# The tridiagonal reduction step rewritten, with small operands in a PSUM bank, and another order of the leaf operations

## What was changed

The reflector x - s e is formed explicitly, and one product of TensorE with it gives both scalars (against y and against the column) that two products gave before; the product of x with y moves behind it and is read only where the tridiagonal entries are made. Seven operations with a scalar read through a pointer and the GpSimd helpers (`x_factor`, `gam`, `gr`, the corrected column) become two-operand operations on VectorE. The nine results of a step that only VectorE reads, and a copy of the unit columns and of 1/s, lie in bank 5 of PSUM, as do seven operands of the leaf, so that most two-operand operations have one operand in PSUM and one in SBUF. The row broadcasts become transposes. Leaf operations move: three and then two of them now stand ahead of the step's first operation.

```diff
-SCHEDULE = (("Lk X2", "S", "rS", "A1", "Ln dp", "", "", "c", "cL c2", "Lmax e2", "t3 rE", "dlt"),
-            ("", "", "", "", "den", "", "", "rden", "ns", "o", "nf f o2", "thr X1 rc2"))
-LATE = ("Lk", "X2")
+SCHEDULE = (("rc2 X1 Lk", "X2", "S", "rS A1", "", "Ln dp", "", "", "c", "cL c2", "e2 Lmax", "t3 rE"),
+            ("dlt", "", "", "", "", "", "", "den", "rden", "ns", "nf f o", "thr o2"))
+LATE = ("rc2", "X1", "Lk", "X2")
...
+            RX = bank[6], bank[1]
+            dv, cv, xy = bank[4][:, 0:STEPS], bank[4][:, 128:128 + STEPS], bank[7][:, 128:128 + STEPS]
+            unitP, SB = bank[5][:, 0:N - 1], bank[5][:, 128:128 + STEPS]
+            def held(i, k, n):
+                return bank[5][0:n, 256 + 2 * i + k % 2:257 + 2 * i + k % 2]
...
+            Ln, cL, X1, Lk = (bank[5][0:1, 288 + 16 * i:288 + 16 * i + LEAF] for i in range(4))
+            rS, rE, rden = (bank[5][0:1, 352 + i:353 + i] for i in range(3))
...  the step on VectorE
+                sgh, ca, es, um, gv, pd, tg, xk, mq = (held(q, k, m) for q in range(9))
                 leaf_part(k, 0)
+                leaf_part(k, 1)
+                leaf_part(k, 2)
                 dve.wait_ge(s_sq, k + 1)
-                ch.mark(TS(sgh[0:m, c], DX[0:m, 2:3], 0.0, 0.5, ALU.is_lt, ALU.subtract))
+                ch.mark(TS(sgh, DX[0:m, 3:4], 0.0, 0.5, ALU.is_lt, ALU.subtract))
                 if k > 0:
+                    ch.mark(TT(ca, x_(k - 1, m), DX[0:m, 2:3], ALU.mult))
+                ch.mark(STT(out=SG[0:m, c], in0=sq[0:m, c], scalar=1e-9, in1=sgh, op0=ALU.max, op1=ALU.mult))
                 dve.wait_ge(s_qg, k)
+                    ch.mark(TT(cb[0:m, c], qg[0:m, k - 1:k], DX[0:m, 0:1], ALU.mult))
+                ch.mark(TT(es, SG[0:m, c], unitP[0:m, c], ALU.mult))
+                    ch.mark(TT(cc[0:m, c], cb[0:m, c], ca, ALU.add))
+                TT(F[0:m, 4 * k + 5:4 * k + 6], x_(k, m), es, ALU.subtract).then_inc(s_rf, 1)
+                    dve.wait_ge(s_mq, k)
+                    dve.wait_ge(s_colp, k)
+                    TT(YC[0:m, k, 1:2], colp[0:m, c], held(8, k - 1, m), ALU.subtract).then_inc(s_col, 1)
                 dve.wait_ge(s_ax, k + 1)
-                ... av, SG, yv (the first and the last with a pointer scalar)
-                ch.mark(TT(v1[0:m, c], DX[0:m, 2:3], SG[0:m, c], ALU.subtract))
-                dve.reciprocal(SB[0:m, c], SG[0:m, c]).then_inc(s_sb, 1)
-                dve.reciprocal(rv[0:m, c], v1[0:m, c]).then_inc(s_rv, 1)
+                    TT(YC[0:m, k, 0:1], AX_[0:m, 0:1], cc[0:m, c], ALU.subtract).then_inc(s_y, 1)
+                ch.mark(dve.reciprocal(SB[0:m, c], SG[0:m, c]))
+                ch.mark(TT(nv[0:m, c], SG[0:m, c], DX[0:m, 3:4], ALU.subtract))
-                ch.mark(TT(um[0:m, c], yv[0:m, c], SB[0:m, c], ALU.mult))
+                ch.mark(TT(um, YC[0:m, k, 0:1], SB[0:m, c], ALU.mult))
+                ch.mark(dve.reciprocal(rn[0:m, c], nv[0:m, c]))
-                ... dm, nw (pointer scalar), F = dm * rv
+                ch.mark(TT(pd, um, YC[0:m, k, 1:2], ALU.subtract))
+                ch.mark(TT(gv, rn[0:m, c], SB[0:m, c], ALU.mult))
+                TT(p_(k, n), pd[0:n], rn[0:n, c], ALU.mult).then_inc(s_pg, 1)
+                ch.mark(TT(xg[0:n, c], x_(k, n), gv[0:n], ALU.mult))
+                ch.mark(TT(xms[0:n, c], xg[0:n, c], SB[0:n, c], ALU.mult))
                 dve.wait_ge(s_dy, k + 1)
-                ... x, q1 (both with a pointer scalar), q2, k2, qg (pointer scalar)
+                STT(out=x_(k + 1, n), in0=xms[0:n, c], scalar=dv[0:n, c], in1=um[0:n],
+                    op0=ALU.mult, op1=ALU.subtract, reverse1=True).then_inc(s_x, 1)
+                ch.mark(STT(out=t2[0:n, c], in0=SG[0:n, c], scalar=cv[0:n, c], in1=dv[0:n, c],
+                            op0=ALU.mult, op1=ALU.subtract, reverse1=True))
+                ch.mark(TT(tg[0:n], t2[0:n, c], gv[0:n], ALU.mult))
+                ch.mark(TT(xk[0:n], xg[0:n, c], tg[0:n], ALU.mult))
+                TT(qg[0:n, c], p_(k, n), xk[0:n], ALU.subtract).then_inc(s_qg, 1)
+                    TT(mq[0:n], qg[0:n, c], RX[k % 2][0:n, n - 1:n], ALU.mult).then_inc(s_mq, 1)
...  GpSimd
-                    pool.tensor_tensor(cols[0:n, k + 1:k + 2], colp[0:n, k + 1:k + 2], RXS[0:n, par, n - 1:n],
-                                       ALU.subtract).then_inc(s_col, 1)
-                    x_factor(k + 1)
-                pool.tensor_tensor(gam[0:m, c], SB[0:m, c], rv[0:m, c], ALU.mult).then_inc(s_gr, 1)
-                pool.tensor_tensor(gr[0:m, c], gam[0:m, c], rv[0:m, c], ALU.mult).then_inc(s_gr, 1)
...  ScalarE: the copy of the p rows of the step before now stands ahead of the root
+                act.wait_ge(s_dx, k + 1)
+                act.activation(sq[0:m, c], bank[3][0:m, 4:5], ACT.Sqrt, scale=4.0).then_inc(s_sq, 1)
...  TensorE
-                mm(bank[0][0:n, 0:n], spread(F[0:n, 3 * k + 4:3 * k + 5], n), ident[0:n, 0:n], ...)
+                pe.transpose(bank[0][0:n, 0:n], spread(F[0:n, 4 * k + 6:4 * k + 7], n), ident[0:n, 0:n])
-                mm(RX[k % 2][0:n, 0:n], spread(F[0:n, 3 * k + 3:3 * k + 4], n), ident[0:n, 0:n], ...)
+                pe.transpose(RX[k % 2][0:n, 0:n], spread(F[0:n, 4 * k + 4:4 * k + 5], n), ident[0:n, 0:n])
-                mm(bank[4][0:m, k:k + 129:128], spread(yv[0:m, k:k + 1], m), F[0:m, 3 * k + 2:3 * k + 4], ...)
-                mm(bank[5][0:m, k:k + 1], spread(cols[0:m, k:k + 1] ..., m), ident[0:m, m - 1:m], ...)
+                mm(bank[4][0:m, k:k + 129:128], spread(F[0:m, 4 * k + 5:4 * k + 6], m), YC[0:m, k, :], ...)
+                mm(bank[7][0:1, 128 + k:129 + k], x_k, YC[0:m, k, 0:1], ...)
```

More of the change, by code:

```diff
@@ L141, in gnn_block @@
         LQ = sb("LQ", P, 2 * N)
-        F = sb("F", P, 3 * (STEPS + 2) + 1)
-        av = sb("av", P, STEPS)
+        F = sb("F", P, 4 * (STEPS + 2) + 1)
         RXS = sb("RXS", P, 2, N)
         RPS = sb("RPS", P, 2, N)
-        yv = sb("yv", P, STEPS)
+        YC = sb("YC", P, STEPS, 2)
         sq = sb("sq", P, STEPS)
-        sgh = sb("sgh", P, STEPS)
         SG = sb("SG", P, STEPS)
[L152 to L157, removed]
+        cb = sb("cb", P, STEPS)
+        xg = sb("xg", P, STEPS)
+        cc = sb("cc", P, STEPS)
+        nv = sb("nv", P, STEPS)
+        rn = sb("rn", P, STEPS)
+        t2 = sb("t2", P, STEPS)
         xms = sb("xms", P, STEPS)
         colp = sb("colp", P, STEPS)
[L160 to L166, removed]
         qg = sb("qg", P, STEPS)
@@ L259, in gnn_block @@
         s_ax = sem("x_products")
+        s_rf = sem("reflector_ready")
+        s_mq = sem("column_product_ready")
         s_y = sem("y_ready")
         s_dy = sem("y_dots")
[L262 to L267, removed]
         s_colp = sem("column_half_updated")
@@ L271, in gnn_block @@
         s_qg = sem("q_ready")
+        s_xy = sem("x_with_y_ready")
         s_row = sem("update_rows")
@@ L432, in _ @@
             ch.mark(dve.memset(U[:, :], 0.0))
-            for zeros in (TR[:, :], XB[:, :, :], LR[:, :], REC[:, :, :], RW[:, :, :], PK[:, :, :], lf[:, :], SB[:, :], F[:, :]):
+            for zeros in (TR[:, :], XB[:, :, :], LR[:, :], REC[:, :, :], RW[:, :, :], PK[:, :, :], lf[:, :], bank[5][:, :], F[:, :]):
                 ch.mark(dve.memset(zeros, 0.0))
@@ L436, in _ @@
             A = A0[0:N, :]
-            unit = F[:, 2:2 + 3 * (STEPS + 1)].rearrange("p (k g) -> p k g", g=3)[0:N, :, 0]
+            unit = F[:, 3:3 + 4 * (STEPS + 1)].rearrange("p (k g) -> p k g", g=4)[0:N, :, 0]
             dve.wait_ge(s_adj, 32)
             ch.mark(dve.tensor_copy(unit, ident[0:N, 0:N - 1][:, ::-1]))
+            ch.mark(dve.tensor_copy(bank[5][0:N, 0:N - 1], ident[0:N, 0:N - 1][:, ::-1]))
             ch.mark(dve.tensor_reduce(col[0:N, 0:1], A, AX, ALU.add))
@@ L464, in _, with p_ @@
             ch.wait()
-            dve.tensor_copy(F[0:N - 1, 3:4], A1[0:N - 1, N - 1:N]).then_inc(s_x, 1)
+            ch.mark(dve.tensor_copy(YC[0:N - 1, 0, 1:2], A1[0:N - 1, N - 2:N - 1]))
+            dve.tensor_copy(F[0:N - 1, 4:5], A1[0:N - 1, N - 1:N]).then_inc(s_x, 1)
             DX, AX_ = bank[3], bank[7]
-            y1, xy, r11 = bank[4][:, 0:STEPS], bank[4][:, 128:128 + STEPS], bank[5][:, 0:STEPS]
+            RX = bank[6], bank[1]
[3 more added lines that the diff above has]
+                return bank[5][0:n, 256 + 2 * i + k % 2:257 + 2 * i + k % 2]
             def x_(k, n):
-                return F[0:n, 3 * k + 3:3 * k + 4]
+                return F[0:n, 4 * k + 4:4 * k + 5]
+            def p_(k, n):
+                return F[0:n, 4 * k + 6:4 * k + 7]
             lo, w, wk, t0, t1 = (bi[:, i:i + 1] for i in range(5))
@@ L684, in twisted @@
                 ch.link(STT(out=lam, in0=bi[:, 12:13], scalar=t1, in1=lam, op0=ALU.mult, op1=ALU.add))
-            (S, Lmax, base, A1_, rS, dp, e2, t3, rE, d_l, dlt, sd, d_m, dd, root, den, rden, ns, lmin, e2s) = (
+            (S, Lmax, base, A1_, _, dp, e2, t3, _, d_l, dlt, sd, d_m, dd, root, den, _, ns, lmin, e2s) = (
```

(138 more changed lines are left out.)

## What the kernel has to compute

```python
h = relu(layernorm(x))                          # x: (128, 120, 512)
degv = A.sum(0) + A.sum(1) - diag(A)            # A: (120, 120), the graph
Ln = dinv[:, None] * (diag(degv) - A) * dinv    # dinv = degv ** -0.5
_, U = eigh(Ln)                                 # all eigenvectors of a 120 x 120 matrix
agg = einsum('vn,bvd->bnd', U, h)
out = relu(agg @ W1 + b1) @ W2 + b2
...                                             # a non-local attention block over 'out' gives z
result = x + einsum('bnv,bvd->bnd', U, z) + z   # U taken as [n, v]
```

## The kernel as it stood

| | |
|---|---|
| time, median of 3 runs | 766.26 us (766.25 to 766.43) |
| the profiled execution: span of the slowest core | 764.3 us (cores: 761.7 to 764.3) |
| busy, share of the span | DVE 91%, PE 52%, PEld 41%, POOL 37%, ACT 32% |
| DVE instructions | 4984, 693.3 us |
| chain that ended last, by engine | DVE 51%, issue 22%, PE 20%, ACT 3% |

### One profiled run, no edit

One profiled execution on the slowest core, in us unless ns is written; L12 is line 12 of the kernel. 1 busy time (PEld: TensorE's weight loads), 2 busy tenths in 40 slices (PEclk: granted clock), 3 DMA queues, 4 the chain that ended last, 5 costly groups with the idle time before them and its releaser, 6 DMA issues.

```text
span 764.3 us, 14224 instructions; the slowest of 8 cores (761.7 to 764.3 us)
## 1 busy us (share of the span) xinstructions
PE 393.8 (52%) x2444; PEld 314.7 (41%) x2444; DVE 693.3 (91%) x4984; ACT 246.2 (32%) x965; POOL 280.2 (37%) x1166
## 2 busy tenths in 40 slices
PE   4882047776655544333225316620000179999996
PEld 3772046665544433222113215410000058877873
DVE  6788999999999999999998999999999848888883
ACT  1220023333333343334332219920000034454552
POOL 2551035655555555555552003320000014434432
PEclk9999999999999999999999999975555569999999
DMA  4000000000000000000000003300000001122111
GB/s 87 1 2 0 0 2 1 2 2 1 3 2 0 3 1 3 2 1 3 2 1 2 13 0 91 105 1 0 0 0 0 0 1 52 53 56 75 52 53 52
DMA packets 9406, 13.88 MB, mean 18 GB/s; under 512 B 2666, under 2 KB 3298, under 8 KB 9315
## 3 DMA queue, kind: packets, MB, share of 16 engines
q1 hardware_dynamic: 9315, 12.97, 6.3%
HBM read 9.03 MB, written 3.93 MB: 17 GB/s over the span
## 4 chain that ended last, share of the span: by engine, by line
DVE 51%; issue 22%; PE 20%; ACT 3%; DMA 2%; POOL 1%; DVEq 0%; POOLq 0%; ACTq 0%; SPq 0%
PE bank L1913 9%; DVE yv L873 3%; DVE F L906 2%; DVE dm L894 2%; DMA xin<-in_x_dram 2%; DVE av L864 2%; DVE F L901 2%; DVE sgh L857 2%; PE bank L1978 2%; DVE q L911 2%; DVE nw L898 2%; DVE lf L695 2%; DVE k L920 1%; DVE rv L882 1%; DVE qg L925 1%
## 5 line engine op out<-in xcount | busy, mean ns | idle before, releaser
L1405 ACT ACTIVATE sq<-bank 119x1 f32<-119x1 f32 (+58 forms) x118 | 19.5, 166 | 269.2 <-PE bank L1780 269.2
L1788 PE MATMUL bank<-F,yv 119*119 119x2 f32 (+58 forms) x236 | 42.8, 250 | 107.0 <-DVE yv L873 106.9
L1788 PEld LDWEIGHTS bank<-F,yv 119*119 119x119 f32 (+58 forms) x236 | 32.5, 192 | 128.2 <-DVE yv L873 128.1
L1760 PE MATMUL bank<-C,F 118*118 118x118 f32 (+58 forms) x236 | 53.5, 322 | 44.7 <-DVE F L901 44.5
L1699 POOL TENSOR_TENSOR outL<-outA,outH 121x512 fp32r<-121x512 f32 x16 | 20.7, 1291 | 135.4 <-DVE outH L424 135.4
L1599 POOL TENSOR_TENSOR colp<-LQ,RPS 118x1 f32<-118x1 f32 (+58 forms) x117 | 21.8, 187 | 110.5 <-ACT RPS L1367 110.5
L1760 PEld LDWEIGHTS bank<-C,F 118*118 118x118 f32 (+58 forms) x236 | 32.2, 191 | 54.8 <-DVE F L901 54.7
L1685 POOL TENSOR_TENSOR prn<-pr,rsum 128x512 f32<-128x512 f32 x32 | 33.2, 1057 | 55.9 <-DVE rsum L1315 55.9
L1768 PE MATMUL bank<-C,F 118*118 118x118 f32 (+58 forms) x236 | 51.4, 313 | 0.0
L1878 PE MATMUL bank<-C,ev 120*120 120x120 f32 x1 | 0.5, 456 | 86.2 <-DVE bi L971 86.2
L1784 PE MATMUL bank<-F,LQ 119*119 119x1 f32 (+58 forms) x236 | 40.5, 240 | 0.0
(11 more groups left out here) (552 smaller groups left out, 1824.2 us busy)
## 6 DMA issues: line engine op xcount, KB each, us to landing
xin<-in_x_dram SPq DMA_DIRECT2D x16, 240.0 KB, 2.9
xres<-in_x_dram SPq DMA_DIRECT2D x16, 240.0 KB, 3.0
out_dram<-res SPq DMA_DIRECT2D x16, 240.0 KB, 2.7
w_sb<-in_L_gnn_W_dram SPq DMA_DIRECT2D x2, 256.0 KB
C<-consts_dram SPq DMA_DIRECT2D x1, 326.0 KB, 4.3
gwb<-in_L_gnn_g_w_dram SPq DMA_DIRECT2D x1, 60.0 KB
thb<-in_L_gnn_th_w_dram SPq DMA_DIRECT2D x1, 60.0 KB
phb<-in_L_gnn_ph_w_dram SPq DMA_DIRECT2D x1, 60.0 KB
```

What stands on the lines that cost most here:

```text
L1760: mm(bank[0][0:n, 0:n], spread(F[0:n, 3 * k + 4:3 * k + 5], n), ident[0:n, 0:n], start=True, stop=True).then_inc(s_row, 1)
L1788: mm(bank[4][0:m, k:k + 129:128], spread(yv[0:m, k:k + 1], m), F[0:m, 3 * k + 2:3 * k + 4], start=True, stop=True).then_inc(s_dy, 1)
```

## Expected

VectorE was taken to bound the 48 leaf pairs: 0.64 us more issue time less 0.37 us of stalls, net +13 us; early and last steps -6 us; 766.3 + 13 - 6 = 773 us, between 749 and 792.

## Measured

New time over old: 1.0921, so slower.

The changed kernel takes 836.94 us (median of 4 runs, 836.46 to 837.33) against 766.25 us: a ratio of 1.0921, 95% interval 1.0906 to 1.0937. That is 70.7 us slower.

The account below looks back on a forecast made before the run.

Parts of the forecast that it names:

- the issue time: Leaf steps: the new instruction mix adds 0.64 us per pair of issue time on VectorE, the engine that sets the end.
- the term that it set against it: Leaf steps: against the added issue time, recovered stalls on VectorE give back about 0.37 us per pair.
- VectorE bounds the steps with a leaf: In the 96 steps with a leaf sweep (48 pairs), VectorE bounds the kernel; a pair took 6.01 us.
- 16 more instructions per pair, fewer with a scalar read through a pointer: Leaf steps: a step's own VectorE instructions go from 16 to 24, 1.48 to 1.80 us; 0.64 us more per pair.
- The waits in a pair, some 0.55 us, would shrink by 0.37 us: Second half of a leaf pair: some 0.55 us of its 3.38 us is waiting, of which about 0.37 us is recovered.
- Spreading the leaf operations would fill the waits: Leaf pairs: spreading leaf operations, with the dropped waits on GpSimd and pivot dot, recovers about 0.37 us per pair.
- Dropping the wait on GpSimd would help: Leaf pairs: no longer waiting on GpSimd is part of the about 0.37 us recovered per pair.
- 6 us less ahead of the leaf: The 16 steps before the leaf, bound by a TensorE, GpSimd and VectorE chain: 0.35 us less each, -6 us with last steps.
- The way to the other side: Leaf pairs: PSUM results sooner or mixed operands 0.01 us shorter remove all stalls; pair 5.75 us, kernel 748 us; faster: chance 0.35.

## Review

### Why the direction was right and the size wrong

The forecast was slower, 773 us, with 792 us as the upper bound; it took 836.94 us. The main cause is that the new step is a longer chain of VectorE operations that each await the result just made: with the same instructions but those results not awaited, the kernel took 790.42 us, 46.5 us less. The eight extra instructions per step make up the rest: with eight left out as well it took 763.35 us, a further 27.1 us less, about the time of the kernel before (766.3 us). The two shares hold in this order of removal: with the waits gone, the instructions that went had partly filled other waits.

The direction came out right through the issue time, which the forecast had right; the term that it set against it had the wrong sign.

- **VectorE bounds the steps with a leaf.** Right. 64.8 us of the loss lie between steps 16 and 112, in 48 pairs of steps that grew from about 6.0 to 7.4 us, and there VectorE is hardly ever idle for another engine.
- **16 more instructions per pair, fewer with a scalar read through a pointer (six in a step before, not seven as the section on the change has it, and two after): 0.64 us of issue time.** Right as a sum: summed over the traces the least issue time of a pair rises from 5.22 to 5.83 us, 0.61 us. The sum took 0.13 us for an operation with a pointer scalar, where its own row shows 0.14 us; over many pairs the least is 0.128 us.
- **The waits in a pair, some 0.55 us, would shrink by 0.37 us.** This is the step that failed. They rose by 0.84 us, from 0.71 to 1.55 us. The forecast saw that the second half of a pair waits on its own results, but let the waits only shrink, and priced each new operation at its 0.07 us of issue, with no wait of its own. But many of the new operations read a result made just ahead: `gv`, `xg`, `xms`, x is such a row, and so is `t2`, `tg`, `xk`, `qg`, `mq`. Such a link costs about 0.18 us from start to start where no independent operation stands between, and the step had replaced products that GpSimd made on the side by links of its own. The links should have been counted in the diff: each wait on `ch` for the operation just marked is one.
- **Spreading the leaf operations would fill the waits.** The opposite: with the old table of slots put back alone the kernel took 827.32 us, 9.6 us less. The new table leaves the middle of the second step empty, where its links are.
- **Dropping the wait on GpSimd would help.** It did not, as far as one run can tell: with three products put back on GpSimd the kernel took 847.36 us, 10.4 us more than the changed kernel, so on VectorE they are the cheaper ones as this step is built; but the chain through them to x is nearly as long there (0.87 us against 0.97 us).
- **6 us less ahead of the leaf.** These steps take 3.10 us in the mean against 3.12 us: one term of the saving came, and another ate it. From x to the next step's first operation it went from 1.29 to 1.11 us (means of fourteen steps): TensorE starts the dots of x 0.37 us behind the start of x, not 0.62 us, with 118 matmuls for the p rows in place of 236 (which of the edits did it was not tested alone). From the first operation to x, VectorE's longer chain took 2.00 us and not 1.87 us. The first operation starts 0.03 us behind the end of ScalarE's root, so the path through TensorE and the root still closes the loop there. The forecast left VectorE's longer chain out of these steps. The steps past the leaf became 3 us slower in all, with the same 24 operations in each.
- **The way to the other side: results in PSUM come sooner, or mixed operands issue faster.** The bank helps, but not by what this way needed: with all these operands in SBUF the kernel took 847.29 us, so the bank is worth 10.4 us, most of it where VectorE and GpSimd work at the same time. It removed no link: from `xg` to `xms` it is 0.167 us with the bank and 0.174 us without (first halves of pairs).

On the waits the Trainium skill, page "VectorE: DVE Perf Modes", section "The DRAIN you can't avoid", says that a semaphore after each operation costs nothing over one at the end, measured with eight copies that took 13.88 us. Here, with operations of one element per partition, it does not hold: from `xg` to `xms` it is 0.17 us from start to start in the changed kernel, and 0.06 us in the one that doesn't await the result. The same section says that a next operation that isn't held starts earlier; the trace agrees (starts 0.07 us apart, durations of 0.14 us).

### What to carry to other kernels

On an engine that works through columns of one element per partition, count two things in a diff: the instructions, and the links where one awaits the result just ahead; here a link cost 0.11 us on top of the 0.07 us. Rewriting operations with pointer scalars into more, simpler ones cost time here because the new ones form a chain with too little independent work between its links. Before operations are moved to the busiest engine, ask what its waits were filled with, and keep independent work where the chain is.

### What the runs showed of the hardware

A two-operand operation on one element per partition with one operand in PSUM and one in SBUF held VectorE 0.062 to 0.065 us, with both in SBUF 0.066 to 0.069 us (`qg`, `xk`, medians over the first halves of 35 pairs). With both in SBUF an operation such as `cc` lasted longer beside a working GpSimd, 0.21 us and not 0.145 us in the mean; with one in PSUM it lasted 0.14 us either way. The whole layout was worth 10.4 us. The Trainium skill, page "VectorE: DVE Perf Modes", section "The TRN2 errata", gives VectorE a fixed 120 cycles for a source in PSUM and 58 for one in SBUF; for these small operations the runs show no such price on PSUM. A result awaited on VectorE let the next operation start 0.17 to 0.19 us after its own operation's start, whether it lay in PSUM or in SBUF; on GpSimd a link of the same kind took 0.26 us.
